# Two LoRA mixture layers: the first loads spread over two queues, ids broadcast by their load, x4 and x5 taken before M1, single tiles in the last stage

### Which function is being tuned?

```python
# x: (32, 32, 512) float32, 1024 tokens of 512; ids0, ids1: one id for each batch of 32 tokens
Bx = einsum('bni,bri->bnr', x, c0B[ids0])                 # rank 16 of the adapter picked by id
c  = einsum('bnr,bor->bno', Bx, c0A[ids0])
# first feed-forward: 8 experts, top 2 of a softmax
logits = c @ f0Wr.T ; combine = top2(softmax(logits)), renormalised
x = x + c @ f0W.T + f0b + 2.0 * einsum('ner,eor->no', (c @ f0A) * combine, f0B)
# second conditioning: 8 experts, top 2, a bias of 5 for the id's expert
gates = softmax(top2(x @ c1Wr.T + 5.0 * onehot(ids1)))
z = x @ c1W.T + 2.0 * einsum('bter,bte,eor->bto', x @ c1A, gates, c1B)
# second feed-forward: 4 experts, top 2
x = x + 4.0 * sum over experts of softmax(top2(z @ f1Wr.T)) * (z @ f1A) @ f1B
```

### What does the change do?

The loads up to f0W are shared by the queues of SyncE and ScalarE with equal bytes; x4 and x5 come right behind f0W, ahead of c0A, and the ids later, each id vector loaded to all 128 partitions, so that no matmul spreads them. ScalarE's cast of c0A moves to GpSimd. x4 and x5 are transposed and split ahead of M1; H_half(0) on VectorE and the masks it needs come after those splits. The second half's h0 moves ahead of c1W's products, and log0(0) behind h0(1). In the last stage the pairs of tiles (64 rows each) are replaced by the stacked form (128 rows, two products) for all tiles. The products with c1W are as they were. The diff, cut to its core:

```diff
-    FILLS = [["c0B", "x3", "small", "x5", "a0", "b0", "b1", "b2", "m6"],
-             ["x0", "f0A", "x4", "f1B", "a1", "m0", "m1", "m7"],
-             ["x1", "fW0", "rows"], ["x2", "fW1"], ["fW2", "x6", "c1A"], ["fW3", "x7", "f0B"]]
+    FILLS = [["c0B", "fW1", "small", "f0B", "a0", "b0", "b1", "b2", "m6"],
+             ["x0", "fW2", "rows", "c1A", "f1B", "a1", "m0", "m1", "m7"],
+             ["x1", "fW3", "x6"], ["x2", "x4"], ["x3", "x5"], ["fW0", "f0A", "x7"]]
 # sync queue (after c0B and x2)
-            sp.dma_start(x_sb[:, 3, :], x_tok[:, 3, :]).then_inc(ld["x3"], 16)
-            sp.dma_start(ids_i[:, 0:NB], ids0.rearrange("(a b) -> a b", a=1).to_broadcast([BPT, NB])).then_inc(ld["ids"], 16)
-            sp.dma_start(ids_i[:, NB:NB + TILES], ids1.rearrange("(i q) -> q i", q=BPT),
-                         allow_slow_non_contiguous=True).then_inc(ld["ids"], 16)
-            sp.dma_start(f0W_sb[:, :, :], f0W.rearrange("(k p) d -> p k d", p=P)).then_inc(ld["f0W"], 16)
+            sp.dma_start(x_sb[0:P // 2, 3, :], x_tok[0:P // 2, 3, :]).then_inc(ld["x3"], 16)
+            sp.dma_start(f0W_sb[:, 0:TPB, :], f0W_k[:, 0:TPB, :]).then_inc(ld["f0W"], 16)
+            sp.dma_start(x_sb[:, 4, :], x_tok[:, 4, :]).then_inc(ld["x4"], 16)
             sp.dma_start(c0A_sb[:, :, :, :].rearrange("p e j r -> p e (j r)"), four_rows(c0A)).then_inc(ld["c0A"], 16)
+            sp.dma_start(ids_i[:, 0, :], ids0.rearrange("(a b) -> a b", a=1).to_broadcast([P, NB])).then_inc(ld["ids"], 16)
+            sp.dma_start(ids_i[:, 1, :], ids1.rearrange("(a b) -> a b", a=1).to_broadcast([P, NB])).then_inc(ld["ids"], 16)
             sp.dma_start(f0A_sb[:, :], er_rows(f0A)).then_inc(ld["f0A"], 16)
...
-            sp.dma_start(x_sb[:, HALF:TILES, :], x_tok[:, HALF:TILES, :]).then_inc(ld["xh1"], 16)
-            sp.dma_start(c1W_sb[:, :, :], c1W.rearrange("(p j) d -> p j d", j=C)).then_inc(ld["c1W"], 16)
+            sp.dma_start(x_sb[:, 6:8, :], x_tok[:, 6:8, :]).then_inc(ld["x67"], 16)
...
             sp.dma_start(c1A_sb[:, :], er_rows(c1A)).then_inc(ld["c1A"], 16)
+            sp.dma_start(c1W_sb[:, :, :], c1W.rearrange("(p j) d -> p j d", j=C)).then_inc(ld["c1W"], 16)
 # scalar queue (after x0 and x1)
+            act.dma_start(x_sb[P // 2:P, 3, :], x_tok[P // 2:P, 3, :]).then_inc(ld["x3"], 16)
+            act.dma_start(f0W_sb[:, TPB:C, :], f0W_k[:, TPB:C, :]).then_inc(ld["f0W"], 16)
+            act.dma_start(x_sb[:, 5, :], x_tok[:, 5, :]).then_inc(ld["x5"], 16)
 # GpSimd: no batch_row; the high part of c0A ahead of its repacking
+            pool.wait_ge(ld["c0A"], 16)
+            nc.gpsimd.tensor_copy(c0A_split[0][:, :, :, :], c0A_sb[:, :, :, :].rearrange("p e j r -> p j e r")).then_inc(c0A_hi_made, 1)
             repack("c0A", c0A_sb, c0A_er[:, :, :, :])
 # ScalarE
-            f0W_chunk(0)
-            act.wait_ge(ld["c0A"], 16)
-            nc.scalar.copy(c0A_split[0][:, :, :, :], c0A_sb[:, :, :, :].rearrange("p e j r -> p j e r")).then_inc(hi_ready, 1)
-            for j in range(1, C):
+            for j in range(C):
                 f0W_chunk(j)
+            x_tile(4)
+            x_tile(5)
             H_half(0)
+            act.wait_ge(m1_wide_done, 1)
+            nc.scalar.copy(M1[0][:, :], wide[1][:, :]).then_inc(hi_ready, 1)
             t = take("f0A")
             free("f0A", nc.scalar.copy(f0T_narrow[:, :, 0:ER], cols(t, ER)))
             t = cols(take("small"), NO4)
...
             free("rows", nc.scalar.copy(Q[:, :, ER:ER + E], t[:, :, C1WR_AT:C1WR_AT + E]))
-            act.wait_ge(m1_wide_done, 1)
-            nc.scalar.copy(M1[0][:, :], wide[1][:, :]).then_inc(hi_ready, 1)
-            act.wait_ge(m1_narrow_done, 1)
-            nc.scalar.copy(M1_narrow[:, :], cbank[3][:, 0:N0]).then_inc(narrow_ready, 1)
-            x_tile(4)
-            x_tile(5)
-            x_full(4)
             x_tile(6)
             x_tile(7)
-            exps(E, HALVES[0])
-            x_full(5)
-            x_full(6)
-            x_full(7)
+            act.wait_ge(m1_narrow_done, 1)
+            nc.scalar.copy(M1_narrow[:, :], tbank[0][:, 0:N0]).then_inc(narrow_ready, 1)
+            for i in range(HALF, TILES):
+                x_full(i)
...
-            mixed_T("m0", GROUPS[0])
+            stacked_T("m0", GROUPS[0])
 # VectorE
             for i in range(HALF):
                 x_tile(i)
-            dve.wait_ge(ids_spread, 1)
-            nc.vector.tensor_scalar(mask0[:, :], wide[1][:, ids_at:ids_at + NB], -float(R), part_f[:, 0:1], ALU.mult,
+            f0W_low(0)
+            dve.wait_ge(c0A_hi_made, 1)
+            nc.vector.tensor_tensor(c0A_split[1][:, :, :, :], c0A_sb[:, :, :, :].rearrange("p e j r -> p j e r"),
+                                    c0A_split[0][:, :, :, :].bitcast(F32), ALU.subtract).then_inc(c0A_lo_made, 1)
+            f0W_low(1)
+            dve.wait_ge(ld["ids"], 32)
+            nc.vector.tensor_copy(ids_f[:, :, :], ids_i[:, :, :]).then_inc(setup_step, 1)
+            f0W_low(2)
+            dve.wait_ge(setup_step, 3)
+            nc.vector.tensor_scalar(mask0[:, :], ids_f[:, 0, :], -float(R), part_f[:, 0:1], ALU.mult,
                                     ALU.add).then_inc(setup_step, 1)
...
+            f0W_low(3)
             dve.wait_ge(setup_step, 4)
             nc.vector.tensor_single_scalar(below[:, :], mask0[:, :], float(R) - 0.5, op=ALU.is_lt).then_inc(setup_step, 1)
+            x_tile(4)
...
+            x_tile(5)
+            dve.wait_ge(setup_step, 6)
             H_half(0)
-            f0W_low(0)
-            low("c0A", c0A_split[1][:, :, :, :], c0A_sb[:, :, :, :].rearrange("p e j r -> p j e r"), c0A_split[0][:, :, :, :])
-            for j in range(1, C):
-                f0W_low(j)
             H_low(0)
             low("M1", M1[1][:, :], wide[1][:, :], M1[0][:, :])
-            x_tile(4)
-            x_tile(5)
+            x_tile(6)
+            x_tile(7)
+            for q in range(BPT):
+                s = slice(q * S, (q + 1) * S)
+                nc.vector.tensor_tensor(lang_hit[s, :, :], ids_f[s, 1, q:NB:BPT].unsqueeze(2).to_broadcast([S, TILES, E]),
+                                        expert_f[s, :].unsqueeze(1).to_broadcast([S, TILES, E]), ALU.is_equal)
+            H_half(1)
...
-            interleave(gate0(0), x_tiles(6, 7))
+            interleave(gate0(0))
...
-            mixed_low("m0", GROUPS[0])
+            stacked_low("m0", GROUPS[0])
 # TensorE (order of the first half)
-            spread_ids()
             h0(0, range(0, TPB))
             h0(0, range(TPB, HALF))
-            pe.wait_ge(ld["f0W"], 16)
+            pe.wait_ge(ld["f0W"], 32)
             for j in range(C):
                 f0W_T(j)
+            for i in (4, 5):
+                pe.wait_ge(ld[f"x{i}"], 16)
+                x_tile(i)
+            chunks = [f"fW{j}" for j in range(C)]
+            pe.wait_ge(c0A_hi_made, 1)
+            last = split_products(wide[1][:, :], ..., True, True, "c0A", chunks, chunks)
+            last.then_inc(m1_wide_done, 1)
             ... the transposes of f0A, small and rows ...
-            pe.wait_ge(hi_ready, split_count("c0A"))
-            last = split_products(wide[1][:, :], ..., True, True, "c0A", chunks, chunks)
-            last.then_inc(m1_wide_done, 1)
+            pe.wait_ge(ld["x67"], 16)
+            x_tile(6)
+            x_tile(7)
             pe.wait_ge(repacked, 1)
-            for n in ("f0A", "small"):
+            for n in ("f0A", "small", "rows"):
                 pe.wait_ge(emptied[fill_bank(n)], copied_count(n))
             ... the narrow product of M1, into tbank[0] instead of cbank[3] ...
-            pe.wait_ge(ld["xh1"], 16)
-            x_tile(4)
-            x_tile(5)
+            pe.wait_ge(H_ready, 1)
+            h0(1, HALVES[1])
             pe.wait_ge(narrow_ready, 1)
+            pe.wait_ge(repacked, 2)
+            done("f0B", transposes(fill("f0B"), C, lambda j: er(f0B_er, j)))
+            pe.wait_ge(ld["c1A"], 16)
+            done("c1A", transposes(fill("c1A"), C, lambda c: c1A_sb[:, c * P:(c + 1) * P]))
             log0(0)
-            x_tile(6)
-            x_tile(7)
+            log0(1)
 
             pe.wait_ge(ld["c1W"], 16)
             ... the products with c1W and c1B ...
-            done("f0B", transposes(fill("f0B"), C, lambda j: er(f0B_er, j)))
-            pe.wait_ge(ld["c1A"], 16)
-            done("c1A", transposes(fill("c1A"), C, lambda c: c1A_sb[:, c * P:(c + 1) * P]))
-            h0(1, HALVES[1])
             gated_T("a0", 1, HALVES[0])
...
-            log0(1)
             x1T(0, [0, 1, 2])
 # TensorE (last stage)
-            mixed_T("m0", 4, GROUPS[0])
+            stacked_T("m0", 4, GROUPS[0])
...
-            y_back([0, 1])
-            y(0, 0)
+            y_back([0])
+            y_stacked("m0", 0)
+            y_back([1])
+            y_stacked("m0", 1)
...
-            y(0, 2)
+            y_stacked("m0", 2)
+            y_stacked("m0", 3)
 # y(), now gone: tiles in pairs, 64 rows each
```

(133 more changed lines are left out.)

13 lines of the change are left out of this document (removed).

### What did one profiled run look like?

One profiled execution on the slowest core, in us unless ns is written; L12 is line 12 of the kernel. 1 busy time (PEld: TensorE's weight loads), 2 busy tenths in 40 slices (PEclk: granted clock), 3 DMA queues, 4 the chain that ended last, 5 costly groups with the idle time before them and its releaser, 6 DMA issues.

```text
span 68.5 us, 1175 instructions
## 1 busy us (share of the span) xinstructions
PE 63.3 (92%) x406; PEld 56.3 (82%) x406; DVE 41.8 (61%) x176; ACT 29.9 (44%) x65; POOL 4.3 (6%) x17
## 2 busy tenths in 40 slices
PE   3996999899999999999999999999999999999900
PEld 3985999698999998798789999878998896867800
DVE  4205974991469950474779924899588849586120
ACT  0706994990589518678001006103010223759620
POOL 4500000300004600000000000000000000000000
PEclk9999999999999999999999999999999999999999
DMA  0998999999993000000000000000000000164982
GB/s 0 291 365 234 346 333 272 282 415 412 290 259 59 0 0 0 0 0 10 5 0 0 0 0 5 0 0 0 0 0 0 0 10 0 77 230 159 339 327 99
DMA packets 7330, 8.25 MB, mean 120 GB/s; under 512 B 4036, under 2 KB 4296, under 8 KB 7196
## 3 DMA queue, kind: packets, MB, share of 16 engines
q1 hardware_dynamic: 6892, 7.52, 35.0%
q10 hardware_dynamic: 432, 0.66, 2.7%
HBM read 6.07 MB, written 2.10 MB: 119 GB/s over the span
## 4 chain that ended last, share of the span: by engine, by line
PE 76%; DMA 13%; SPq 4%; issue 1%; ACT 1%
PE c L873 16%; DMA f0A_sb<-in_L_ffn_A_dram 13%; PE t L773 8%; PE w L783 5%; PE w L787 5%; PE w L791 5%; PE w L975 5%; PE c L899 3%; PE c L836 3%; PE c L883 3%; PE c L791 3%; PE c L787 3%; PE c L783 3%; PE c L773 3%; PE w L899 3%; PE c L961 1%
## 5 line engine op out<-in xcount | busy, mean ns | idle before, releaser
L873 PE MATMUL c<-Q,xT 128*128 128x204 f32 x64 | 11.9, 337 | 0.0
L873 PEld LDWEIGHTS c<-Q,xT 128*128 128x128 f32 x64 | 10.9, 190 | 0.1
L346 ACT ACTIVATE expd<-shifted 128x32 f32<-128x32 f32 (+2 forms) x8 | 1.8, 222 | 11.6 <-DVE shifted L626 8.7
L646 DVE SCALAR_TENSOR_TENSOR gated<-picked,inv,c 128x128 f32<-128x128 f32 x16 | 4.6, 344 | 0.1
L819 PE MATMUL w<-gatedT 128*128 128x128 f32 x12 | 2.9, 434 | 1.1 <-DVE gatedT L687 1.1
L659 DVE SCALAR_TENSOR_TENSOR xT<-c,bcol,xT 128x512 f32<-128x512 f32 x4 | 2.9, 748 | 1.5 <-PE c L791 1.5
L378 ACT CAST gatedT_hi<-t 128x512 fp32r<-128x512 f32 x2 | 1.2, 586 | 5.9 <-PE t L773 5.9
L975 PE MATMUL w<-ppT,c1W_sb 128*128 128x68 f32 x32 | 3.7, 273 | 0.0
L390 ACT COPY gatedT<-t 128x256 f32<-128x256 f32 (+1 forms) x3 | 1.3, 444 | 5.4 <-PE t L773 5.4
L659 DVE SCALAR_TENSOR_TENSOR xT<-w,bcol,xT 128x512 f32<-128x512 f32 x4 | 3.0, 749 | 1.1 <-PE w L791 1.1
L975 PEld LDWEIGHTS w<-ppT,c1W_sb 128*128 128x128 f32 x32 | 3.7, 192 | 0.0
(11 more groups left out here) (177 smaller groups left out, 152.8 us busy)
## 6 DMA issues: line engine op xcount, KB each, us to landing
out_dram<-x_sb SPq DMA_DIRECT2D x7, 256.0 KB, 2.5
f0W_sb<-in_L_ffn_W_base_dram SPq DMA_DIRECT2D x1, 1024.0 KB, 7.6
x_sb<-in_x_dram SPq DMA_DIRECT2D x1, 1024.0 KB, 8.3
c1W_sb<-in_L_cond_W_dram SPq DMA_DIRECT2D x1, 1024.0 KB, 11.3
x_sb<-in_x_dram ACTq DMA_DIRECT2D x2, 256.0 KB, 4.1
x_sb<-in_x_dram SPq DMA_DIRECT2D x2, 256.0 KB, 4.5
c0B_sb<-in_L_cond_B_dram SPq DMA_DIRECT2D x1, 256.0 KB, 3.1
c0A_sb<-in_L_cond_A_dram SPq DMA_DIRECT2D x1, 256.0 KB, 8.6
```

What stands on the lines that cost most here:

```text
L646: last = nc.vector.scalar_tensor_tensor(out=gated[:, tiles[k], :].rearrange("p (e r) -> p e r", r=R), in0=pk[:, k, :].unsqueeze(2).to_broa ...
L873: last = nc.tensor.matmul(cbank[i // TPB][:, o:o + NQ], xT[:, c, i * P:(i + 1) * P], Q[:, c, :], start=(c == 0 and i % TPB == 0), stop=(c ...
```

### How fast was the old version?

| | us |
|---|---|
| median of 3 runs (69.27 to 70.03) | 69.61 |
| the profiled execution: its own time / its span | 70.26 / 68.5 |
| TensorE busy (406 matmuls) | 63.3 (92%) |
| VectorE busy | 41.8 (61%) |
| ScalarE busy | 29.9 (44%) |
| DMA, 8.25 MB, loads until about 21 us | mean 120 GB/s |
| TensorE's waits for x1 and for f0A, as the waits list them | 0.5 and 0.2 |
| the chain that ended last: TensorE's share | 76% |
| transposes of f0W end; of f0A start | 12.69; 12.95 |
| ScalarE's four copies out of the banks of small and rows | 0.21 + 0.43 + 0.21 + 0.25 |
| the product that spreads the ids (L825) | 0.31 |

### Faster or slower?

Slower: a run takes 3.0% more time than it did.

The changed kernel takes 71.71 us (71.56 to 72.23, five runs) against 69.78 us before on the same chip: 1.030 times as long, with an interval of 1.024 to 1.036. Medians are of all executions; the ratios leave out those that ran in a slower state, longer than the kernel's others.

The account below looks back on a forecast made before the run. The prediction took TensorE as the bound, busy 63.3 of 68.5 us. It set 3.3 us of holes against 0.5 of gains and 0.3 already there, plus 0.2 for the last stage, and forecast 71.5 us, likely 70.0 to 73.2.

Parts of the forecast that it names:

- TensorE bounds the kernel: TensorE busy 63.3 of 68.5 us, nearly without a gap from 13 to 65 us, so any new hole counts in full.
- H would come near 18.7: On VectorE, six subtractions and the small mask steps from 13.8 us would give H near 18.7.
- f0A's bank be free near 20.5: ScalarE casts H, casts M1 and copies f0A, 0.6 us each, so that bank is free at about 20.5.
- TensorE and VectorE would wait for c0A: c0A lands at 13.2 instead of 11.95, then 0.6 us for GpSimd's cast; VectorE waits for it, TensorE waits 0.6.
- the new holes would be 3.3 us: New holes on TensorE from the order of the lists, about 3.3 us before gains are taken off.
- The 2 us ahead of x7: TensorE stands at about 18.5 and waits 2 us to fill x7.
- 0.4 for the narrow product: TensorE's wait of 0.4 us for the narrow product, after its wait to fill x7.
- 0.3 for x7's high part: TensorE's wait of 0.3 us for x7's high part, counted after that for the narrow product.
- 0.3 us that the earlier list already had: Part of the holes that the earlier list already had, 0.3 us, subtracted from the 3.3 us of new holes.
- f0A's wait of 0.2: A short wait for f0A, 0.2 us, that may shrink; counted within gains of 0.5 us in all.
- The start was to win up to 0.5 us: The ids' product goes (0.3 us), waits for x1 and f0A (0.5 and 0.2) may shrink; 0.5 in all.
- The last stage was to cost 0.2 us: Four products replacing six paired ones per two tiles: +0.1 us for four tiles; a longer VectorE split may add 0.1.

### Why was the prediction right on the time, and where its steps missed?

The main cause of the loss is the order of the lists around H. The mask product H_half(0) was put behind the low parts of f0W, c0A, x4 and x5 on VectorE; ScalarE, whose next entry was H's cast, stood idle for about 3 us (2.93 and 3.40 in the two profiles) and copied f0A only after it; TensorE could not fill x7 into f0A's bank and stood still, 0.9 to 1.4 us, with no slack behind it. With ScalarE's and VectorE's lists alone put in a better order, the changed kernel took 69.87 us, 1.000 of the kernel before (0.996 to 1.004), where it had taken 1.030 and 1.027; with H alone moved ahead of x4 and x5 on VectorE the hole shrank by 0.90 us and the time by 0.82.

- That TensorE bounds the kernel and a hole in its first half counts in full: right. 0.90 us less hole gave 0.82 us, and from x1T on TensorE's own work takes 34.0 us in both kernels.
- That H would come near 18.7 and f0A's bank be free near 20.5: it came in the first profile (H from 18.48, f0A's copy from 20.19), but for another reason. f0W's transposes ran 2 us late there. In the second profile H started at 17.59 and f0A's copy ended at 19.90; with eight warm-up products, where f0W's transposes were on time, at 17.16 and 19.47.
- That TensorE and VectorE would wait for c0A, 0.6 us and more: this is the step that failed. c0A landed by 12.1 to 12.6 in the six profiles, not at 13.2; M1's first pass never waited for it, and VectorE at most 0.49 us. What it did cost came by a way that the prediction did not have: in three of the kernels built to test the change M1's last pass took 1.40 to 1.50 us in place of 1.08, waiting for the low part of f0W that stands behind c0A's on VectorE. In both profiles of the changed kernel it took 1.08.
- That the new holes would be 3.3 us: over-sized. The 2 us ahead of x7 measured 1.41 as a wait, and 1.75 with what two groups of four transposes cost over one of eight. The 0.6 for c0A, 0.4 for the narrow product and 0.3 for x7's high part did not appear in the changed kernel.
- The order's own saving was sized well. Without the hole x1T starts 19.84 us after f0W's transposes, in the kernel before 20.28; the prediction had subtracted 0.3 us that the earlier list already had, and counted a share of f0A's wait of 0.2, against these 0.44.
- The start was to win up to 0.5 us, by the ids' product that goes and by shorter waits for loads. It won nothing: in the changed kernel's two profiles f0W's transposes began 2.0 and 0.6 us later than before, in the first for x1 and at half pace, in the second for x3. The 0.6 was not all lost: with the lists mended f0W's transposes began 0.4 us earlier than in the second profile, and x6's at the same time (17.95 and 17.94). With the loads back on their old queues the kernel took 1.021 of the kernel before, against 1.030 and 1.027, with intervals that overlap, so a share of the queues is not shown.
- The last stage was to cost 0.2 us. It cost nothing measurable: 34.01 against 34.03 us from x1T's first product to the last.
- The sum itself does not come out. Its terms, 3.3 of holes less 0.5 and 0.3, plus 0.2 for the last stage, make 2.7 us, and 72.3; the forecast of 71.5 has 1.9.

So the predicted 71.5 us met the measured 71.71 with the right cause and with luck in the sizes: 1.55 us too much hole, against a start that won nothing and 0.8 us that the sum dropped without a term. By the traces the lists cost 1.75 us (2.63 from x6's transposes to the narrow product in the changed kernel, 0.88 with the lists mended), and all else in the change comes to nothing measurable (69.87 against 69.94 us); 1.65 to 1.93 us were measured. The changed kernel and the one with mended lists ran on different chips, each beside the kernel before, so the 1.77 us between them may hold a little of the chip. Why the first profile was slow at its start was not settled. A later c0B (a gap of 0.68 us behind the warm-up) was present, but gaps of 0.34 and 0.46 us did no harm in other kernels, and no run had a gap of 0.68 without the late x1.

### What carries over to other kernels?

When an operation moves down one engine's list, look for the entry that waits for it in the next engine's list, and then at everything behind that entry: here a product that nobody needed early blocked, through its cast, a copy that freed a bank. Where the bound engine has no slack, the hole costs at least what it lasts: here a wait of 1.41 us cost 1.75, as it also split a group of matmuls. How long the engine between them stands idle says little, since ScalarE stood 2.93 us with the mended lists too; what counts is when the copy comes. The cure can be a swap of list entries, with no work removed. Where two kernels are laid side by side from a common point, a wait between that point and the change can hide part of the gain, as M1's last pass did here with 0.4 us. And compare a second execution before a delay in one profile is put down to the change: the first profile here showed a 2 us late start that did not come back.

### What did the runs show of the hardware?

A hole of 1.4 us on TensorE can cost more than itself. In the profiled execution of the changed kernel with its old queues the granted clock fell to 0.50 of 2.4 GHz, that is 1.2 GHz, some 0.8 us behind the end of the hole of 1.44 us and stayed there until about 23.8 us. Eight narrow matmuls took 2.04 us instead of 1.17, and the execution 72.65 us where its neighbours took 71.14 to 71.39. The changed kernel's second profile shows the same after 1.41 us. From the narrow product to the third pass of the second half's h0 both need 4.47 us, 2.92 where the clock stayed: 1.55 us lost. The stretches of the second profile (us, busy time and instructions of each engine, TensorE's granted clock, DMA share, GB/s):

```profile
19.00:20.00 1.00, 0.05 (x1) 0.05 (x1) 1.00 (x2) 1.00 (x4) 0.28 (x1) 1.00 1.09 342
20.00:21.00 1.00, 1.00 (x7) 0.83 (x8) 0.47 (x2) 1.00 (x5) 0.00 (x0) 0.91 0.99 248
21.00:22.00 1.00, 1.00 (x6) 1.00 (x6) 1.00 (x2) 0.40 (x1) 0.00 (x0) 0.50 0.53 108
```

The clock does not fall every time: with eight warm-up products the profiled execution had a hole of 1.36 us and kept 1.00. A mean granted clock of 0.975 or 0.976 stands for two of that kernel's four executions, one of four with the old queues, one of seven of the changed kernel and one of six with H moved ahead (its profiled execution had a hole of 0.51), and for none of the ten with mended lists or the thirty of the kernel before that ran beside them. That the hole is what brings the clock down was not tested further. The Trainium skill, in "TensorE: Matmul & The Clock Gate", Part 1, says that the throttled state is the default and that activity releases it; these traces agree as far as a standstill comes ahead of the fall.

The granted-clock column does not show every slow stretch. In the first profile of the changed kernel it reads 1.00 from 6.7 to 10 us while twelve transposes take 2.82 us; with eight warm-up products the same twelve took 1.53. c0B's four transposes took 1.09 us in that profile and 0.63 in the second, both at 1.00 in the column. The durations have to be read beside it.

VectorE's subtraction for c0A's low part took 1.07 us where GpSimd's copy of c0A ran beside it (mended lists: 13.24, the copy from 13.16), and 0.68 where that copy had ended (first profile of the changed kernel: 14.45, the copy from 13.17 for 0.61).

Transfers of the same kernel land at different times from one execution to the next: c0B's transposes began at 4.35 us in one profile of the changed kernel and at 4.02 in the other.
